# Graph attention with layer norm on eight cores: the last five tiles summed with the probabilities as weights

### What does this kernel compute?

```python
Wh = item_embs @ W                      # x: 4096x64, W: 64x64
We = entity_embs @ W                    # entities: 4096x64
scores = (Wh @ a1)[:, None] + (We @ a2)[None, :]
e = jnp.where(scores > 0, scores, 0.2 * scores)
e = jnp.where(adj > 0, e, -9e15)
attention = jax.nn.softmax(e, axis=1)
h_prime = attention @ entity_embs + item_embs
x = layernorm(x + elu(h_prime))         # rows of 64, eps 1e-5
```

### Which lines change?

The last five tiles are no longer summed as `ent` (weights, 65 columns) times `prob` (moving, 256 columns), which gives 65x256, but as `prob` (weights, 128 columns) times `ent` (moving, 65 columns), which gives 128x65 for each of the four row blocks. This sum is laid out by row and needs no copy and no turn. Group four's sum thus ends at tile 26; it is copied whole by ScalarE between tiles 30 and 31 of the first halves, turned by TensorE ahead of tile 31's first half, and added by VectorE. Then each half takes one more addition, straight from PSUM. The moments of the first half now come ahead of the addition for the second. The semaphores `last_copied`, `last_turned`, `end_copied` and the buffer `numer_end` are dropped.

```diff
+LAST_COPY_AT = 30
+LAST_TURN_AT = 31
...
+        end_bank = (numer[G % 2], absent)
...
-            dve.wait_ge(sums_turned, G - 1)
-            for n in range(2):
-                dve.wait_ge(last_sums, 1)
-                nc.vector.tensor_copy(numer_sb[:, HALVES[n]], numer[(G - 1) % 2][0:FE, HALVES[n]]).then_inc(last_copied, 1)
+            dve.wait_ge(uniform_added, 1)
+            take_sums(G - 1)
...
             def finish_sums(n):
                 part = halves_of(n)
-                dve.wait_ge(last_turned, n + 1)
-                dve.wait_ge(uniform_added, 1)
-                nc.vector.tensor_tensor(acc[:, part, :], (turned, absent)[n][:, 0:CH * FE].rearrange("p (c f) -> p c f", f=FE)[:, part, :],
-                                        scaled[:, part, :], ALU.add).then_inc(last_made, 1)
+                dve.wait_ge(last_sums, n + 1)
+                dve.wait_ge(acc_made, G)
+                nc.vector.tensor_tensor(acc[:, part, :], end_bank[n][:, 0:CH * FE].rearrange("p (c f) -> p c f", f=FE)[:, part, :],
+                                        acc[:, part, :], ALU.add).then_inc(last_made, 1)
...
             finish_sums(0)
             divide(0)
+            find_moments(0)
             finish_sums(1)
-            find_moments(0)
-            dve.wait_ge(last_turned, 3)
-            dve.wait_ge(last_made, 2)
-            nc.vector.tensor_tensor(acc[:, CH // 2:CH, :], lev[:, 0:CH // 2 * FE].rearrange("p (c f) -> p c f", f=FE),
-                                    acc[:, CH // 2:CH, :], ALU.add).then_inc(last_made, 1)
             divide(1)
...
                     make_end_prob(0, t)
+                    if t == LAST_COPY_AT:
+                        copy_sums(G - 1)
...
-            if EXP_FIRST:
-                exp_half(0)
-            act.wait_ge(last_sums, 2)
-            nc.scalar.copy(numer_end[:, :], numer[G % 2][0:FE, HALVES[1]]).then_inc(end_copied, 1)
-            if not EXP_FIRST:
-                exp_half(0)
+            exp_half(0)
...
             def end_sums(n, t):
-                part = HALVES[n]
                 pe.wait_ge(prob_made, half_done(n, t))
-                mm = nc.tensor.matmul(numer[(G - 1 + n) % 2][0:FE, part], ent[:, t, :], prob[:, t, part],
-                                      start=n == 1 and t == TILES - APART, stop=t == TILES - 1, skip_group_check=True)
+                for c in range(n * CH // 2, (n + 1) * CH // 2):
+                    mm = nc.tensor.matmul(end_bank[n][:, columns(c)], prob[:, t, c * P:(c + 1) * P], ent[:, t, :],
+                                          start=t == TILES - APART and c == n * CH // 2, stop=t == TILES - 1, skip_group_check=True)
                 if t == TILES - 1:
                     mm.then_inc(last_sums, 1)
...
-            for t in range(TILES - APART, TILES):
-                end_sums(0, t)
             pe.wait_ge(sums_copied, G - 1)
             for t in range(TILES - APART, TILES):
-                for n in range(2):
-                    if t == TILES - APART + TURN_END_AT[n]:
-                        pe.wait_ge(acc_made, G - 1)
-                        turn_end(n)
+                if t == LAST_TURN_AT:
+                    turn_sums(G - 1)
+                end_sums(0, t)
+            pe.wait_ge(reached_made, done(G - 1))
+            for t in range(TILES - APART, TILES):
                 end_sums(1, t)
-            pe.wait_ge(low_row_made, done(G - 1))
-            turn_end(2)
```

More of the change, by code:

```diff
@@ L53 @@
 APART = 5
-TURN_END_AT = (2, 2)
-EXP_FIRST = True
+LAST_COPY_AT = 30
+LAST_TURN_AT = 31
 WARM = 4
@@ L191, in gat_layernorm @@
         rstd = sb("rstd", [P, CH], F32)
-        numer_end = sb("numer_end", [FE, N_I // 2], F32)
         centered = sb("centered", [P, CH, F], F32)
@@ L268, in gat_layernorm @@
         last_sums = sem("last_sums")
-        last_copied = sem("last_copied")
-        last_turned = sem("last_turned")
         last_made = sem("last_made")
@@ L276, in gat_layernorm, with columns @@
         y_out_by_pool = sem("y_out_by_pool")
-        end_copied = sem("end_copied")
+        def columns(c):
+            return slice(c * FE, (c + 1) * FE)
+        end_bank = (numer[G % 2], absent)
         def tile_of(buf, t, n=1):
@@ L520, in finish_sums @@
                 part = halves_of(n)
-                dve.wait_ge(last_turned, n + 1)
-                dve.wait_ge(uniform_added, 1)
-                nc.vector.tensor_tensor(acc[:, part, :], (turned, absent)[n][:, 0:CH * FE].rearrange("p (c f) -> p c f", f=FE)[:, part, :],
-                                        scaled[:, part, :], ALU.add).then_inc(last_made, 1)
+                dve.wait_ge(last_sums, n + 1)
+                dve.wait_ge(acc_made, G)
+                nc.vector.tensor_tensor(acc[:, part, :], end_bank[n][:, 0:CH * FE].rearrange("p (c f) -> p c f", f=FE)[:, part, :],
+                                        acc[:, part, :], ALU.add).then_inc(last_made, 1)
             def divide(n):
                 part = halves_of(n)
-                dve.wait_ge(last_made, (1, 3)[n])
+                dve.wait_ge(last_made, n + 1)
                 nc.vector.reciprocal(rden[:, part].unsqueeze(2), acc[:, part, F:FE]).then_inc(rden_made, 1)
@@ L803, in first_sums, with last_of @@
                 nc.tensor.matmul(numer[0][0:FE, part], ent[:, 0, :], prob[:, 0, part], start=n == 0, stop=False, skip_group_check=True)
+            def last_of(g):
+                return min(START[g + 1], TILES - APART) - 1
             def sums(t):
@@ L810, in sums @@
                 mm = nc.tensor.matmul(numer[g % 2][0:FE, :], ent[:, t, :], prob[:, t, :],
-                                      start=t == START[g], stop=t == START[g + 1] - 1, skip_group_check=True)
-                if t == START[g + 1] - 1:
+                                      start=t == START[g], stop=t == last_of(g), skip_group_check=True)
+                if t == last_of(g):
                     mm.then_inc(sums_made, 1)
[L815 to L826, removed]
             def end_sums(n, t):
-                part = HALVES[n]
                 pe.wait_ge(prob_made, half_done(n, t))
-                mm = nc.tensor.matmul(numer[(G - 1 + n) % 2][0:FE, part], ent[:, t, :], prob[:, t, part],
-                                      start=n == 1 and t == TILES - APART, stop=t == TILES - 1, skip_group_check=True)
+                for c in range(n * CH // 2, (n + 1) * CH // 2):
+                    mm = nc.tensor.matmul(end_bank[n][:, columns(c)], prob[:, t, c * P:(c + 1) * P], ent[:, t, :],
+                                          start=t == TILES - APART and c == n * CH // 2, stop=t == TILES - 1, skip_group_check=True)
                 if t == TILES - 1:
```

### Where does the old version spend its time?

One profiled execution on the slowest core, in us unless ns is written; L12 is line 12 of the kernel. 1 busy time (PEld: TensorE's weight loads), 2 busy tenths in 40 slices (PEclk: granted clock), 3 DMA queues, 4 the chain that ended last, 5 costly groups with the idle time before them and its releaser, 6 DMA issues.

```text
span 66.8 us, 962 instructions; the slowest of 8 cores (65.3 to 66.8 us)
## 1 busy us (share of the span) xinstructions
PE 55.7 (83%) x258; PEld 22.5 (34%) x258; DVE 53.0 (79%) x123; ACT 45.5 (68%) x121; POOL 31.6 (47%) x39
## 2 busy tenths in 40 slices
PE   2948999999946999999959999999999999992000
PEld 1325336473211333234303534333333435551000
DVE  2058592860889979999999999999999979688850
ACT  3400670289638995999849999769988999925120
POOL 5007990000000000798999980799999974002200
PEclk9999999999999999999999999999999999999755
DMA  0879999999999999999970200000000000000101
GB/s 0 165 186 196 226 140 135 142 137 132 169 135 157 155 186 164 191 159 179 157 137 7 79 0 0 0 0 10 0 0 5 0 0 0 0 0 0 37 2 39
DMA packets 2469, 5.73 MB, mean 86 GB/s; under 512 B 352, under 2 KB 1120, under 8 KB 2464
## 3 DMA queue, kind: packets, MB, share of 16 engines
q0 software_dynamic: 1152, 4.19, 41.4%
q1 hardware_dynamic: 1168, 1.34, 8.5%
q10 hardware_dynamic: 144, 0.13, 0.7%
HBM read 9.73 MB, written 0.13 MB: 148 GB/s over the span
## 4 chain that ended last, share of the span: by engine, by line
PE 38%; DMA 30%; DVE 14%; issue 5%; ACT 5%; POOL 3%; SPq 1%; DVEq 0%
PE numer L810 25%; DMA adj<-adj_t 25%; PE numer L831 6%; DMA ent<-ent_rows 6%; DVE z L502 3%; DVE wall L368 3%; POOL adj L308 3%; PE absent L765 3%; DVE m_row L387 2%; DVE m_wall L411 2%; ACT prob L655 1%; ACT reached L596 1%; ACT ent_fold L658 1%; SPq L286 1%; PE turned L843 1%
## 5 line engine op out<-in xcount | busy, mean ns | idle before, releaser
L810 PE MATMUL numer<-prob,ent 128*65 128x512 f32 x52 | 24.8, 598 | 0.8 <-ACT prob L655 0.8
L323 POOL TENSOR_TENSOR m_wall<-m_row,wall 128x512 bf16<-128x512 bf16 x17 | 21.4, 1287 | 2.7 <-DVE m_row L387 2.7
L655 ACT ACTIVATE prob<-z,s_bias 128x512 f32<-128x512 f32 x26 | 17.7, 716 | 3.5 <-DVE z L502 3.5
L502 DVE SCALAR_TENSOR_TENSOR z<-s1p,s_kink,m_wall 128x512 f32<-128x512 f32 x26 | 18.4, 742 | 0.3
L583 ACT ACTIVATE thermo<-steps_row,s_next 128x128 bf16<-128x128 bf16 x30 | 9.8, 391 | 2.9 <-DVE s_next L448 2.9
L810 PEld LDWEIGHTS numer<-prob,ent 128*65 128x65 f32 x52 | 6.3, 137 | 10.8 <-issue 6.8
L315 POOL TENSOR_TENSOR ent_fold<-ent_fold 128x256 f32<-128x256 f32 (+1 forms) x2 | 1.2, 591 | 17.2 <-ACT ent_fold L658 17.1
L368 DVE TENSOR_SCALAR wall<-adj 128x2048 bf16<-128x2048 bf16 x8 | 7.0, 872 | 2.9 <-DMA adj<-adj_t 2.9
L765 PE MATMUL absent<-wall,thermo 128*128 128x512 bf16 x32 | 8.2, 379 | 0.1
L713 PE MATMUL turned<-ent,ones 128*128 128x512 f32 x8 | 6.5, 960 | 1.3 <-DMA ent<-ent_rows 1.3
L308 POOL DMA_DIRECT2D adj<-adj_t x8 | 4.4, 594 | 3.8 <-DMA ent<-ent_rows 3.8
(11 more groups left out here) (113 smaller groups left out, 67.1 us busy)
## 6 DMA issues: line engine op xcount, KB each, us to landing
adj<-adj_t POOLq DMA_DIRECT2D x8, 512.0 KB, 17.7
ent<-ent_rows SPq DMA_DIRECT2D x1, 325.0 KB, 5.4
ent<-ent_rows SPq DMA_DIRECT2D x1, 260.0 KB, 3.9
ent<-ent_rows SPq DMA_DIRECT2D x1, 195.0 KB, 5.8
ent<-ent_rows ACTq DMA_DIRECT2D x1, 130.0 KB, 2.1
ent<-ent_rows SPq DMA_DIRECT2D x1, 130.0 KB, 3.9
xt<-x_t SPq DMA_DIRECT2D x1, 128.0 KB, 5.8
xr<-x_rows SPq DMA_DIRECT2D x1, 128.0 KB, 1.9
```

The lines of the kernel that those rows point to most:

```text
L323: nc.gpsimd.tensor_tensor(m_wall[:, t % YR, :], m_row[:, g % 2, :], tile_of(wall, t), ALU.add).then_inc(m_wall_by_pool, 1)
L502: nc.vector.scalar_tensor_tensor(out=z[:, t % ZR, :], in0=s1p[:, :], scalar=s2_kink[:, t:t + 1], in1=m_wall[:, t % YR, :], op0=ALU.max, op ...
L655: nc.scalar.activation(prob[:, t, :], z[:, t % ZR, :], ACT.Exp, bias=s2_bias[:, t:t + 1]).then_inc(prob_made, 1)
L810: mm = nc.tensor.matmul(numer[g % 2][0:FE, :], ent[:, t, :], prob[:, t, :], start=t == START[g], stop=t == START[g + 1] - 1, skip_group_ch ...
```

### How long did it take before?

| | us |
|---|---|
| time, median of 3 (lowest to highest) | 68.93 (68.77 to 69.36) |
| the profiled execution's own time | 68.97 |
| its span, slowest core (core 3) | 66.8 |
| spans of the eight cores | 65.3 to 66.8 |
| TensorE busy with matmuls | 55.7 (83%) |
| VectorE busy | 53.0 (79%) |
| ScalarE busy | 45.5 (68%) |
| mean granted TensorE clock, core 3 | 0.972 |

### Did it help?

The kernel now needs 1.3% less time.

The kernel after took 68.12 us (median of 4 runs, 67.99 to 68.27) beside 68.85 us for the kernel before on the same chip. The ratio is 0.9873 with an interval of 0.9823 to 0.9922, so by the ratio the change takes off 0.87 us (0.54 to 1.22); the two medians are 0.73 us apart. The profiled execution took 68.26 us, and its slowest core has a span of 66.4 us.

The account below looks back on a forecast made before the run. The prediction took TensorE's matmuls to bound the stretch up to the last sum, with VectorE's first-half moments then holding the last addition. That addition comes 0.45 us earlier: 68.93 less 0.45 is 68.5 us, between 67.9 and 69.6.

Parts of the forecast that it names:

- The likeliest case, within 1%: Whole kernel: the time stays within 1% of the kernel before; chance 0.53.
- faster by over 1%: Whole kernel: the time falls by more than 1%; chance 0.27.
- TensorE's price of the new form: Last five tiles' sums on TensorE: 40 records at 0.116 us, 4.65 us in all, against 4.3 us before.
- The way to a slower kernel: Last five tiles' sums: loads don't hide, 0.161 us a record, 70.0 us; slower by over 1% had chance 0.20.
- VectorE doesn't let all of TensorE's gain through: Kernel's end: last addition could start at 60.6 us but waits for the first half's moments, until 60.85.
- How much it lets through: Kernel's end: h some 0.4 us earlier, eh about 0.35, the second half's addition 0.45.
- the moment at which ScalarE is free for eh: ScalarE near the end: with the whole copy ahead of its last exps, free near 59.45 us.
- The rest of the tail is unchanged: After the last addition: nothing changes, so its 0.45 us gain passes whole into the time, 68.93 to 68.5 us.

### Why was the prediction right, and where it was short?

The forecast was 68.5 us with a range of 67.9 to 69.6, and the measured 68.12 us lies in it. The likeliest case, within 1%, was narrowly missed: the ratio is 0.9873 (0.9823 to 0.9922), or 0.87 us, and the case that came, faster by over 1%, had a chance of 0.27. The direction and most of the mechanism were right; the gain was forecast at 0.45 us, about half of what was measured, and a part of it was not seen at all.

**The main cause.** Most of the gain is at the end of the kernel, where the last store is issued 0.62 us earlier after the first record of the last five tiles' sums (9.43 us before, 8.81 after). Three things make it up together. The first half's sum lies by row in PSUM and needs no copy and turn, so its addition starts 0.56 us earlier (2.78 for 3.34), and so do its moments. The second half's last sum is added straight from PSUM, with no copy and turn (before, 0.92 us from the start of the copy to the addition). And VectorE makes the first half's moments while it would otherwise wait for that sum. Two chains end close together there, and one alone gives little: with only the second half by row the last store came 0.05 us earlier, with only the first half 0.32, with both 0.62. With both, but the last addition put ahead of the first half's moments again, the store came at 9.40, and nearly all of the gain was gone.

The rest lies outside the spans: the launch's time exceeds the longest core's span by 0.33 us less than before (mean 1.85 for 2.18). Its cause is not shown. In the kernel before, with three memsets moved from VectorE to GpSimd and no work moved at the end, this excess fell as much, from 2.18 to 1.85 us; but four memsets more on VectorE in the kernel after didn't raise it (1.78). The sum of both is 0.62 + 0.33 = 0.95 us, inside the measured interval of 0.54 to 1.22.

**TensorE's price of the new form: right.** The forecast had 0.116 us for each of 40 records, by a load of 0.107 us that overlaps the stream. Twenty records took 2.40 us, the last of them 0.28, so a step is (2.40 - 0.28) / 19 = 0.112 us. The last sum ended 4.83 us after the first record, for 4.93 before; the forecast had it at 5.08 (60.5 us), which had no effect, as VectorE comes to the addition later. The way to a slower kernel, a load that doesn't hide behind a stream of 65 columns (0.161 us a record), did not come. The Trainium skill, TensorE: Matmul & The Clock Gate, section LDWEIGHTS (loading the stationary operand), has a load last about its columns divided by 1.2, in nanoseconds, an estimate of 107 ns for 128 columns. With that the trace agrees, as the step of 0.112 us is that load and little more.

**VectorE doesn't let all of TensorE's gain through: right.** The forecast had the last addition wait for the first half's moments and not for TensorE. The last addition starts 0.38 us after the last sum ends, right behind the first half's moments. One more matmul on TensorE (0.22 us) left the addition at 5.21 us and the store at 8.80.

**How much it lets through: too small, and this is the step that missed.** The forecast had the first half's h (the sum divided and added to the input) 0.4 us earlier, its exp eh 0.35 and the last addition 0.45. Measured were 0.56, 0.57 and 0.68. Two terms were mis-sized. The larger is the moment at which ScalarE is free for eh: the forecast had 59.45 us, 0.72 us later than the 58.73 of the kernel before, for the copy of group four's sum ahead of ScalarE's last exps. The copy held them up by 0.46 (they end 3.77 us after the first record of the end sums, for 3.31 before): it took 0.56 us, and the exp behind it started 0.47 us after the copy's own start. The other is h. The forecast had the first half's addition at 58.2 us, which is where it came (2.78 us after the first record) and 0.56 earlier than before, yet it counted 0.4 us for h. So the exps were over (59.40 us) when h was ready (59.42), and eh came as early as the first half's addition let it. From eh to the last addition took 1.39 us, as forecast; the 0.22 us that eh gained on the forecast are found again in the last addition.

**"The rest of the tail is unchanged": off by 0.06 us, the other way.** From the last addition to the last store it took 3.60 us for 3.54. The two h of the second half took 0.68 us for 0.62, while GpSimd made its last product; with only the first half by row that product was over in time and the two h took 0.48. The Trainium skill, SBUF — State Buffer, section Who interferes with whom, says that a VectorE instruction with two SBUF inputs contends with a GpSimd instruction that reads SBUF; by that the second h would stand while the product runs, and the trace agrees (0.49 us in the chain for the second h here, and 0.29 for that of the first half, where GpSimd has nothing to do).

**Not seen at all: the 0.3 us outside the spans.** The forecast took the change in the span for the change in the time. From the 68.85 us of the same chip, the gain at the end alone gives 68.2 us and both together 67.9; the measured 68.12 lies between. That this is within the range is owed to the range and not to the forecast of this term. A second timing of the kernel after (67.68 us beside 68.94) has a gain of 1.26 us, more than both.

**What stays open.** What makes the excess 0.3 us smaller is not known: it went with fewer VectorE instructions once and didn't come back with more, and a late instruction packet goes with the larger excess in most kernels, but not in all. By the median the kernel after gained 0.73 us in the first timing and 1.26 in the second; what lies between these and 0.95 is not explained. And the kernel with only the second half by row took 69.72 us for 69.50, though its store comes 0.05 us sooner and its mean span is equal (66.56 for 66.54); the cores lay further apart in those runs, for a reason not found.

### What carries over to other kernels?

Where two chains end close together, find both before shortening one: one alone gave 0.05 us here and the other 0.32, both 0.62. Look at the order of the calls on the engine where they meet: a wait put ahead of work that is ready took 0.59 of the 0.62 back. Choose the weights by the layout that is needed next: here a sum laid out by row cost TensorE about as much as one that must be copied and turned (40 records of 0.112 us for 20 of 0.216), and it saves the copy and turn where they stand at the very end. Count events from a mark inside each core, where these two kernels repeat within 0.01 us, and look separately at the time less the longest span.

### What did the hardware show that was not expected?

- The time outside the spans is not a constant of the launch. It was 2.14 to 2.31 us in all runs of the kernel before and 1.80 to 1.91 with three memsets moved from VectorE to GpSimd. Which property of the program sets it is open.
- A packet of 8 KB on the instruction queue starts 1.1 to 2.0 us after the last work of the core, or not at all, by a few instructions of VectorE's program and by their order. With the second half's addition put ahead of the first half's moments, six of eight cores had it and two had not, and the excess varied from 1.75 to 2.23 us from run to run.
- A weight load of 128 f32 columns hides a stream of 65 columns behind it: 0.112 us a step, though both use all 128 rows of the array (`128*128` in the rows). The trace's own durations (0.19 us a load, 0.28 a matmul) are far longer than the step.
